# Moving every fourth state's product to GpSimd and scanning both channel halves at once in a two-layer Macaron kernel on eight cores

### What does this kernel compute?

```python
x = x + 0.5 * ffn0(layernorm(x))
x = x + mamba(layernorm(x))                  # 256 channels, 16 states
x = x + 0.5 * ffn0(layernorm(x))
x = x + 0.5 * ffn1(layernorm(x))
x = x + spectral_attention(layernorm(x))     # DFT, unit magnitudes, cumulative sum, inverse DFT
x = x + 0.5 * ffn1(layernorm(x))

def mamba(x):                                # the part that matters here
    ...                                      # in-projection, convolution, u, z, B, C
    dt = softplus(dt_lo @ W_dt.T + b_dt)
    A = -exp(A_log)                          # (256, 16)
    def step(h, dt_t, B_t, C_t, u_t):
        dA = exp(dt_t[:, None] * A)
        h = h * dA + dt_t[:, None] * B_t * u_t[:, None]
        return h, (h * C_t).sum(-1)
    y = scan(step, h0=0) + u * D_skip
    return (y * silu(z)) @ W_out.T
```

### What was edited?

For the states 3, 7, 11 and 15 of each span the scan writes to one of two new SBUF buffers `h_sb` and not over the decay in PSUM, and the product with C is done on GpSimd and not on VectorE. The decay's bank of such a state is free when its scan is done; the next decay but one no longer waits for its product. In span 0 one scan instruction over 512 elements takes both channel halves, and not one of 256 for each. To set the state to zero at the seam, `dt` of the second half's first token is overwritten with 2e28 after `dt*u` has been made, so that its decay is zero for every state; A is kept at or below -1e-26 for that, in an instruction on VectorE that takes the place of one on ScalarE. The semaphore `mult_done` becomes `mult_dve` and `mult_pool`. All of `PLAN` is a new order.

```diff
@@ -30,6 +30,7 @@
 PARTS = 3
 REAL, IMAG = DIM // 2 + 1, DIM // 2 - 1
 LN_EPS, MAG_EPS = 1e-5, 1e-8
+SEAM, SLOWEST = 2e28, 1e-26
 
 
 PAIR_ORDER = (tuple(range(PAIRS[0])), (SHARED_PAIR,) + tuple(range(EXPERTS)))
@@ -58,75 +59,76 @@
...
+POOL_EVERY, H_RING = 4, 2
 XT_SETS = 4
...
 PLAN = {
-    "prep0": (0, 46, 1, 3, 12, 11, 10, 16, 28, 21, 35, 41, 38),
...
+    "prep0": (5, 10, 6, 11, 8, 14, 7, 16, 34, 24, 39, 46, 48),
...
@@ -239,7 +241,7 @@
         return ("sp",)[0:loads] + ("act", "pool" if split_on_pool(s.t) else "dve")
     if k == "m_c":
         carries = s.span + 1 < len(SPAN_STARTS)
-        return ("dve",) + ("act",) * carries
+        return ("pool" if mult_on_pool(s.n) else "dve",) + ("act",) * carries
     if k == "yt" and s.call in LAST_CALLS:
         return ("sp", "pe", "dve")
     if k == "m_sp2":
@@ -247,6 +249,16 @@
     if k == "m_dt":
         return ("pe", "act", "dve") if relu_on_vector(s.span) else ("pe", "act")
     return PARTS_OF[k]
+
+
+def mult_on_pool(n):
+
+    return n % POOL_EVERY == POOL_EVERY - 1
+
+
+def mults(state, on_pool):
+
+    return sum(mult_on_pool(i % STATES) == on_pool for i in range(state + 1))
 
 
 def drives_on_pool(span):
@@ -507,6 +519,7 @@
         bc = sb("bc", [STATES, 2, W])
         bc_sb = sb("bc_sb", [P, BC_RING, 2, W])
         scan = sb("scan", [P, DRIVE_RING, HALVES, W])
+        h_sb = sb("h_sb", [P, H_RING, HALVES, W])
         carry = sb("carry", [P, STATES, HALVES])
 
 
...
@@ -573,6 +586,26 @@
         def bc_wait(e, s):
 
             e.wait_ge(bc_loaded[s.state % BC_RING], 16 * (s.state // BC_RING + 1))
+
+        def mult_wait(e, state):
+
+            if mults(state, False):
+                e.wait_ge(mult_dve, mults(state, False))
+            if mults(state, True):
+                e.wait_ge(mult_pool, mults(state, True))
+
+        def h_of(state):
+
+            if mult_on_pool(state % STATES):
+                return h_sb[:, (mults(state, True) - 1) % H_RING]
+            return decay[state % DECAY_RING]
+
+        def h_taken(e, state):
+
+            if mult_on_pool(state % STATES):
+                e.wait_ge(scan_done, HALVES * (state + 1))
+            else:
+                e.wait_ge(mult_dve, mults(state, False))
 
         def c_of(s):
             return bc_sb[:, s.state % BC_RING, 1, :].unsqueeze(1).to_broadcast([P, HALVES, W])
@@ -654,7 +687,7 @@
                     sp.wait_ge(bc_stored, 16 * (s.span + 1))
                     if s.state >= BC_RING:
 
-                        sp.wait_ge(mult_done, s.state - BC_RING + 1)
+                        mult_wait(sp, s.state - BC_RING)
                         sp.wait_ge(drive_ready, s.state - BC_RING + 1)
                     sp.dma_start(bc_sb[:, s.state % BC_RING, :, :],
                                  bc_dram[s.span, s.n].partition_broadcast(P)) \
@@ -793,7 +826,8 @@
                 elif k == "m_add":
 
 
-                    pe.wait_ge(mult_done, s.state + 1)
+                    pe.wait_ge(mult_pool if mult_on_pool(s.n) else mult_dve,
+                               mults(s.state, mult_on_pool(s.n)))
                     if s.n == 0:
                         if s.mc > 0:
                             pe.wait_ge(mc_free, s.mc)
@@ -957,21 +991,22 @@
                         nc.scalar.activation(a_exp[:, :, :], a_log, ACT.Exp).then_inc(a_ready, 1)
                     act.wait_ge(exp_ready, s.span + 1)
                     nc.scalar.activation(dt_log, dt_log, ACT.Ln, bias=1.0).then_inc(log_ready, 1)
-                    if s.span == 0:
-                        act.wait_ge(a_ready, 1)
-                        nc.scalar.activation(a_neg[:, :, :], a_exp[:, :, :], ACT.Copy, scale=-1.0) \
-                            .then_inc(a_ready, 1)
                 elif k == "m_c":
-                    act.wait_ge(mult_done, s.state + 1)
-                    nc.scalar.activation(carry[:, s.n, :], decay[s.state % DECAY_RING][:, :, W - 1], ACT.Copy) \
+                    if mult_on_pool(s.n):
+                        act.wait_ge(scan_done, HALVES * (s.state + 1))
+                    else:
+                        act.wait_ge(mult_dve, mults(s.state, False))
+                    nc.scalar.activation(carry[:, s.n, :], h_of(s.state)[:, :, W - 1], ACT.Copy) \
                         .then_inc(carried, 1)
                 elif k == "m_exp":
                     act.wait_ge(dt_ready, s.span + 1)
                     act.wait_ge(a_ready, 2)
                     if s.state >= DECAY_RING:
-                        act.wait_ge(mult_done, s.state - DECAY_RING + 1)
+                        h_taken(act, s.state - DECAY_RING)
                         act.wait_ge(carried, min(s.state - DECAY_RING + 1, (SPANS - 1) * STATES))
                     for h in range(HALVES):
+                        if s.state == 0 and h == 1:
+                            act.wait_ge(seam_ready, 1)
                         nc.scalar.activation(decay[s.state % DECAY_RING][:, h, :], dt[:, s.span, h, :],
                                              ACT.Exp, scale=a_neg[:, h, s.n:s.n + 1]) \
                             .then_inc(decay_ready, 1)
@@ -1132,28 +1167,44 @@
                     dve.wait_ge(relu_ready, s.span + 1)
                     dve.sem_inc(misc_free, 1)
                 elif k == "m_sp2":
+                    if s.span == 0:
+                        dve.wait_ge(a_ready, 1)
+                        ts(a_neg[:, :, :], a_exp[:, :, :], -1.0, -SLOWEST, ALU.mult, ALU.min) \
+                            .then_inc(a_ready, 1)
                     dve.wait_ge(log_ready, s.span + 1)
                     dve.wait_ge(relu_ready, s.span + 1)
                     tt(dt[:, s.span], dt_relu, dt_log, ALU.add).then_inc(dt_ready, 1)
                     if not drives_on_pool(s.span):
                         dve.wait_ge(dt_ready, s.span + 1)
                         tt(dtu[:, s.span], dt[:, s.span], u[:, s.span], ALU.mult).then_inc(dtu_ready, 1)
+                    if s.span == 0:
+
+                        dve.wait_ge(dtu_ready, 1)
+                        nc.vector.memset(dt[:, 0, 1, 0:1], SEAM).then_inc(seam_ready, 1)
                 elif k == "m_scan":
                     dve.wait_ge(decay_ready, HALVES * (s.state + 1))
                     dve.wait_ge(drive_ready, s.state + 1)
                     if s.span > 0:
                         dve.wait_ge(carried, (s.span - 1) * STATES + s.n + 1)
-                    for h in range(HALVES):
-                        h_out = decay[s.state % DECAY_RING][:, h, :]
+                    drive = scan[:, s.state % DRIVE_RING]
+                    if mult_on_pool(s.n) and mults(s.state, True) > H_RING:
+                        turn = mults(s.state, True) - H_RING
+                        dve.wait_ge(mult_pool, turn)
+                        dve.wait_ge(carried, min(s.state - H_RING * POOL_EVERY + 1, (SPANS - 1) * STATES))
+                    if s.span == 0:
+                        both = decay[s.state % DECAY_RING].rearrange("p h t -> p (h t)")
                         nc.vector.tensor_tensor_scan(
-                            h_out, h_out, scan[:, s.state % DRIVE_RING, h, :],
-                            carry[:, s.n, h:h + 1] if s.span else 0.0, ALU.mult, ALU.add) \
-                            .then_inc(scan_done, 1)
-                elif k == "m_c":
+                            h_of(s.state).rearrange("p h t -> p (h t)"), both, drive.rearrange("p h t -> p (h t)"), 0.0,
+                            ALU.mult, ALU.add).then_inc(scan_done, HALVES)
+                    for h in range(HALVES if s.span else 0):
+                        nc.vector.tensor_tensor_scan(
+                            h_of(s.state)[:, h, :], decay[s.state % DECAY_RING][:, h, :], drive[:, h, :], carry[:, s.n, h:h + 1],
+                            ALU.mult, ALU.add).then_inc(scan_done, 1)
+                elif k == "m_c" and not mult_on_pool(s.n):
                     dve.wait_ge(scan_done, HALVES * (s.state + 1))
                     bc_wait(dve, s)
                     tt(scan[:, s.state % DRIVE_RING], decay[s.state % DECAY_RING],
-                       c_of(s), ALU.mult).then_inc(mult_done, 1)
+                       c_of(s), ALU.mult).then_inc(mult_dve, 1)
                 elif k == "m_gate":
 
                     dve.wait_ge(mc_full, s.mc + 1)
@@ -1244,6 +1295,11 @@
                     tt(scan[:, s.state % DRIVE_RING], dtu[:, s.span],
                        bc_sb[:, s.state % BC_RING, 0, :].unsqueeze(1).to_broadcast([P, HALVES, W]),
                        ALU.mult).then_inc(drive_ready, 1)
+                elif k == "m_c":
+                    pool.wait_ge(scan_done, HALVES * (s.state + 1))
+                    bc_wait(pool, s)
+                    tt(scan[:, s.state % DRIVE_RING], h_of(s.state), c_of(s), ALU.mult) \
+                        .then_inc(mult_pool, 1)
                 elif k == "a_pow":
                     pool.wait_ge(sq_ready, s.span + 1)
                     pairs = power[:, :, :, 1:1 + IMAG]
```

(16 more changed lines are left out.)

### What did one profiled run look like?

One profiled execution on the slowest core, in us unless ns is written; L12 is line 12 of the kernel. 1 busy time (PEld: TensorE's weight loads), 2 busy tenths in 40 slices (PEclk: granted clock), 3 DMA queues, 4 the chain that ended last, 5 costly groups with the idle time before them and its releaser, 6 DMA issues.

```text
span 279.5 us, 4524 instructions; the slowest of 8 cores (275.2 to 279.5 us)
## 1 busy us (share of the span) xinstructions
PE 238.1 (85%) x1398; PEld 192.3 (69%) x1398; DVE 178.4 (64%) x474; ACT 160.0 (57%) x324; POOL 138.0 (49%) x124
## 2 busy tenths in 40 slices
PE   7599999934727749979989999993999999999995
PEld 5598887823304306747738899982999898879994
DVE  1566547446998889999997356344397354865331
ACT  3457566997569862978745534454634467334450
POOL 2007453959726586249720535462227606470562
PEclk9759999995895986999999999999599999999999
DMA  3864531272542422244000000000000000000001
GB/s 67 276 170 137 174 114 38 62 243 62 142 129 69 133 111 78 77 108 118 1 1 2 0 2 0 0 4 0 0 2 1 0 2 1 1 2 0 2 1 38
DMA packets 9512, 16.56 MB, mean 59 GB/s; under 512 B 1288, under 2 KB 2832, under 8 KB 9360
## 3 DMA queue, kind: packets, MB, share of 16 engines
q1 hardware_dynamic: 9488, 16.27, 19.7%
HBM read 15.94 MB, written 0.33 MB: 58 GB/s over the span
## 4 chain that ended last, share of the span: by engine, by line
PE 52%; DVE 15%; ACT 14%; issue 10%; DMA 3%; POOL 3%; SPq 1%; ACTq 0%; DVEq 0%; POOLq 0%
PE y L752 15%; PE flow L673 10%; PE flow L674 9%; PE flow L675 9%; DVE decay L1148 7%; ACT decay L975 4%; PE misc L726 3%; DVE scan L1155 3%; DMA x<-x_dram 3%; POOL val L1235 2%; ACT xn L868 1%; PE m_c L689 1%; PE misc L706 1%; ACT L975 1%; DMA bc_sb<-bc_dram 1%
## 5 line engine op out<-in xcount | busy, mean ns | idle before, releaser
L1235 POOL TENSOR_TENSOR val<-val,spread_w 128x512 f32<-128x512 f32 x56 | 71.7, 1290 | 78.2 <-ACT spread_w L890 50.1
L673 PE MATMUL flow<-xt_hi,w_hi 128*128 128x256 f32 x240 | 78.5, 327 | 4.2 <-DVE w_lo L1002 2.7
L674 PE MATMUL flow<-xt_lo,w_hi 128*128 128x256 f32 x240 | 69.7, 290 | 0.0
L675 PE MATMUL flow<-xt_hi,w_lo 128*128 128x256 f32 x240 | 69.5, 290 | 0.0
L752 PE MATMUL y<-val,w_down 128*128 128x256 f32 x240 | 60.9, 383 | 0.8 <-POOL val L1235 0.6
L1084 DVE TENSOR_TENSOR val<-val,flow 128x512 f32<-128x512 f32 x56 | 38.1, 686 | 33.5 <-PE flow L675 22.4
L673 PEld LDWEIGHTS flow<-xt_hi,w_hi 128*128 128x128 f32 x240 | 47.6, 198 | 8.3 <-DVE xt_lo L1025 5.4
L674 PEld LDWEIGHTS flow<-xt_lo,w_hi 128*128 128x128 f32 x240 | 47.7, 199 | 0.6 <-issue 0.2
L752 PEld LDWEIGHTS y<-val,w_down 128*128 128x128 f32 x240 | 42.0, 190 | 8.1 <-POOL val L1235 2.2
L675 PEld LDWEIGHTS flow<-xt_hi,w_lo 128*128 128x128 f32 x240 | 47.4, 198 | 0.0
L898 ACT ACTIVATE val<-flow 128x512 f32<-128x512 f32 x60 | 35.0, 597 | 21.2 <-PE flow L675 13.5
(11 more groups left out here) (150 smaller groups left out, 293.0 us busy)
## 6 DMA issues: line engine op xcount, KB each, us to landing
bc_sb<-bc_dram SPq DMA_DIRECT2D x32, 256.0 KB, 3.4
stage<-split_dram SPq DMA_DIRECT2D x15, 256.0 KB, 4.8
w_down<-down_dram SPq DMA_DIRECT2D x1, 1152.0 KB, 7.9
w_down<-down_dram SPq DMA_DIRECT2D x1, 768.0 KB, 10.3
sel<-sel_dram SPq DMA_DIRECT2D x1, 288.0 KB, 8.4
stage<-split_dram SPq DMA_DIRECT2D x1, 264.0 KB, 5.9
proj<-proj_dram SPq DMA_DIRECT2D x1, 257.5 KB, 3.4
x<-x_dram SPq DMA_DIRECT2D x2, 128.0 KB, 5.0
```

What stands on the lines that cost most here:

```text
L673: nc.tensor.matmul(out, w[0], xs[0], start=True, stop=False)
L674: nc.tensor.matmul(out, w[0], xs[1], start=False, stop=False)
L675: return nc.tensor.matmul(out, w[1], xs[0], start=False, stop=True)
L1235: tt(v, v, spread_of(s), ALU.mult).then_inc(cb_pool, 1)
```

### What were the times without the change?

| what | us |
|---|---|
| median of 3 runs | 283.12 (282.47 to 286.01) |
| the profiled execution | 281.25 |
| span of its slowest core (core 2) | 279.5 |
| spans of all cores | 275.2 to 279.5 |
| TensorE busy | 238.1 (85%) |
| VectorE busy | 178.4 (64%) |
| ScalarE busy | 160.0 (57%) |
| GpSimd busy | 138.0 (49%) |

### Did it help?

Slower: a run takes 0.75% more time than it did.

The changed kernel takes 284.56 us in the median, against 285.14 us for the kernel before in the same rounds; both medians hold executions in which one die ran at a lower clock, so the ratio is taken over the others: 1.0075, with a 95% interval of 1.004 to 1.011. The change makes the kernel 0.75% slower, about 2.1 us. The profiled execution took 284.56 us (281.25 before); the spans of its cores are 277.4 to 282.8 us (275.2 to 279.5 before).

The account below looks back on a forecast made before the run. VectorE was taken to bound the scans, TensorE the end from about 150 us. Span 0's 4.0 us, perhaps 1 from span 1 and about 0.6 from decay banks made 5.6: 283.1 to 277.5 us, range 272.5 to 283.0.

Parts of the forecast that it names:

- VectorE sets the pace where the scans stand: Scans of both spans: VectorE 9.0 of 10 us busy at 80 us, 9.4 at 110 us; TensorE sets the end from about 150.
- 1 us was to come through: Span 1: of 2.7 - 0.6 = 2.1 us saved, nearly full TensorE lets perhaps 1 us through.
- Eight products at 0.685 us each: Both spans' scans: eight products leave VectorE for GpSimd, taking 8 x 0.685 = 5.5 us off VectorE.
- One long scan saves 0.14 us over two short ones: Span 0: 32 scans of 0.682 us become 16 of an estimated 1.23 us, saving 2.2 us.
- The 0.3 us that were set against it: VectorE, counted in span 0's share: a memset and the small A instruction give back some 0.3 us.
- Span 0 gives 4.0 us, and they reach the end whole: Span 0's scans: 2.7 + 2.2 - 0.3 - 0.6 = 4.0 us, reaching the end whole as later expert calls start earlier.
- The last state's product on GpSimd was to add 0.6 us: Path to the gate: the last state's product, on GpSimd, makes it 0.6 us longer in each span.
- The 0.6 us that decay banks coming free earlier were to bring: Scans' 4.0 us of waiting for ScalarE: decay banks free earlier may take off about 0.6 us.
- The later expert calls start that much earlier, and are as long as before: Expert calls after span 0: they start earlier by span 0's share, so its 4.0 us should reach the end whole.
- GpSimd has room, and its in-order queue was the strongest way to a slower time (287 us): GpSimd: room later, full at 60 us; products waiting for scans hold up drives, costing VectorE 10.2 us; slower had chance 0.07.
- the 3 us that were allowed for it: Whole kernel: the new order may move the forecast time by 3 us either way.

### Why was the prediction wrong?

277.5 us were forecast, 5.6 below the kernel before; the change is 0.75% (1.004 to 1.011) slower than it. The main cause is a loss that was not counted: in the changed kernel TensorE's half clock falls on the first products of the third expert call, and the stretch between the two gates, the gating products that end the scans of span 0 and of span 1, with that call in it, takes 46.9 us and not 44.6. With 36 products of zeros that kept TensorE at work around the gate of span 0, the clock was full in that call, the stretch took 44.8 us, and the kernel came to 1.0006 of the kernel before (0.9966 to 1.0045). The same filler in the kernel before gave 1.0029 (0.9992 to 1.0066), no gain. So the clock explains about 0.7% (0.2 to 1.2 if the two intervals are put together), as much as the whole measured loss. One program alone shows it too, the long scan in the old order: on a core where the half clock fell on the call's products the gates were 47.4 us apart, and 44.4 on one where it did not.

The other part is a gain that was counted too high: about 4.0 us were to come off span 0's scans, and 1.5 came. Whether the change would be a small gain at full clock is open. The filler that gave the clock back delays the third call by 0.9 us itself, and no run kept the clock up without it.

Point by point:

**VectorE sets the pace where the scans stand.** Right for span 0: from the first scan to the gate VectorE's busy time fell from 37.4 to 35.7 us and its idle time stayed 6.2 (medians of the cores), so what left VectorE came off the time. Four products taken off it, with nothing else changed but their places, were 2.2 us there (44.4 to 42.2 us). For span 1, where 1 us was to come through since TensorE was seen to be nearly full (9.4 of 10 us busy), nothing shows in the changed kernel's time. With filler, at full clock, VectorE was idle 3.1 to 4.5 us in the third call and not 1.7, so most of what it was spared became idle time. But the call itself was shorter there: 27.9 us from its first product to its last copy on seven of eight cores, against 28.9 in the kernel before, and 28.4 in the new order with all products on VectorE, on the two cores whose clock was full. So at full clock 0.5 to 1 us stands in the call, part of which may be due to the state of span 1 that went ahead of the gate; a later first product (10.1 us behind the gate with filler, 9.0 before) takes it away again.

**Eight products at 0.685 us each.** The price was a little high. These instructions overlap. In the kernel before, core 2 (start, length, engine, line, names, count):

```profile
72.33 1.27 DVE L1148 TENSOR_TENSOR_SCAN decay<-decay,scan 128x256 f32<-128x256 f32 x2
73.64 0.69 DVE L1155 TENSOR_TENSOR scan<-decay,bc_sb 128x512 f32<-128x512 f32 x1
74.25 1.27 DVE L1148 TENSOR_TENSOR_SCAN decay<-decay,scan 128x256 f32<-128x256 f32 x2
```

From the start of the product to that of the next scan are 0.61 us (74.25 - 73.64). Four of them make 2.4 us, eight 4.9, and not 5.5.

**One long scan saves 0.14 us over two short ones.** This term was mis-sized. The length of the long scan was estimated right, at 1.23 us; what it replaces was not. Two scans in a row take 1.27 us together, as the first and third of these rows show, since the second starts before the first has ended; they do not take twice 0.682. The saving is 0.05 us each, 0.8 us for sixteen, and not 2.2. The long scan alone, in the old order, gave 1.0033 (0.9981 to 1.0085). The 0.3 us that were set against it, for a memset and the small instruction with A, came from no row: the two took 0.06 and 1.10 us in the changed kernel, ahead of the first scan, and VectorE then waited for ScalarE.

**Span 0 gives 4.0 us, and they reach the end whole.** Four products (2.4) and sixteen scans (0.8) make 3.2 us, and in the changed order two states of span 1 stand ahead of the gate and not one, four scan instructions for 2.75 us where two took 1.39. The last state's product on GpSimd was to add 0.6 us; VectorE, with two states of span 1 to do, waited 0.3 us for it at the gate. That leaves 3.2 - 1.4 - 0.3 = 1.5, which is what was measured. The 0.6 us that decay banks coming free earlier were to bring do not show, as VectorE's idle time stayed the same. The state that the order moved ahead of the gate is work that the third call no longer has beside it, but that call's time is TensorE's, as above.

**The later expert calls start that much earlier, and are as long as before.** This step failed worst: the sum has no term for TensorE's clock. The third call starts on a TensorE that is at half clock. One program shows what that costs: with the long scan alone in the old order, three cores had the low clock on the call's first products for 6.8 us and took 40.7 us for the call, five had it earlier and took 37.7 to 38.5, and from gate to gate two of them differed by 3.0 us. The traces show what TensorE did before the fall: it had little work (1.29 of 4 us before, 1.97 of 4 after). They also show that before the change the low stretch was over when the call began. Why it falls later is open: in the profiled executions it stands on the call's products on six of eight cores in the new order with all products on VectorE, and on three with the long scan alone in the old one, so the products on GpSimd are not needed for it. Where it falls is what differs, and not how much there is of it: the mean granted clock of a core, in the median over ten executions and more, is 0.935 after and 0.932 before. The Trainium skill tells how such waits of TensorE are paid for, in TensorE: Matmul & The Clock Gate, section "HAM oscillation — how this bites in real kernels": stretches in which TensorE waits bring the half clock back, and the next stretch of products pays for it. The trace agrees: 19 products in 4 us at a granted clock of 0.50, and 36 in 4 us at 1.00 with filler.

One core of eight does not fit. In the profile of the changed kernel core 1 had no low stretch there, and its call yet took 40.4 us: GpSimd waited 4.92 us for a transfer with B and C, so that its instructions behind it came late, and TensorE then stood idle 1.25 us for one of GpSimd's products and 1.32 us for one `cb`. So on one core in eight GpSimd's queue did what the clock did on seven.

**GpSimd has room, and its in-order queue was the strongest way to a slower time (287 us).** As the cause of this result it is not borne out. With all products on VectorE in the new order the kernel took 1.0144 (1.008 to 1.0208), with eight on GpSimd 1.0075 (1.004 to 1.011): they look like a gain of 0.7%, and span 0's scans are 2.2 us shorter with them. The same eight products in the old order took the kernel to 1.028 (1.0214 to 1.0346), 291.57 us, but not by the step that was named. A product was to wait in the queue for its scan; on each core GpSimd waited for a scan only once, for 1.3 to 1.8 us. What the traces show there is that the products stand behind other work of GpSimd, and start 23.4 us behind their scans in sum (15.1 in the changed kernel, medians), that TensorE waits to add them, and that six taps of the convolution on VectorE take 5.9 us and not 2.9, their lengths added up, beside GpSimd's instructions. No run took these apart.

The new order is not free: with the long scan and all products on VectorE it took 1.0144, the old one 1.0033 (0.9981 to 1.0085), a difference of 1.1% or 3 us, within the 3 us that were allowed for it. The eight places that the products took in that run were chosen by hand, so part of the 1.1% may be those places. Two parts of it are seen in the traces: the low clock stands on the third call's products on six of eight cores and not on three, and the call's first product comes 10.1 us behind the gate and not 9.0, as a small instruction of VectorE ahead of it is held up by GpSimd (below).

### What carries over to other kernels?

What a cheaper instruction is worth is read from start to start in the timeline and not from its length, and its worth ends where another engine sets the pace. Before a stage is made shorter, look at the granted clock of TensorE around it: a stage that left TensorE little to do was followed here by a stretch at half clock, and whether that stretch fell on idle time or on the next dense products was worth 3.0 us here between cores of one program. Where it falls on them, a few products of zeros in the idle stretch are a quick test of it; where the clock was full already, they cost time (46.2 us for the stretch, against 44.6).

### What did the runs show of the hardware that was not expected?

**VectorE and GpSimd hold each other up, on instructions of VectorE with two inputs in SBUF.** The instruction that makes `shift` for the third call's normalization, 128x2 elements, in the kernel before, core 2; then the same and GpSimd's run of drives in the kernel after, core 6.

```profile
110.36 0.15 DVE L1018 SCALAR_TENSOR_TENSOR shift<-moments,rstd 128x2 f32<-128x2 f32 x1
```

```profile
109.62 1.25 DVE L1053 SCALAR_TENSOR_TENSOR shift<-moments,rstd 128x2 f32<-128x2 f32 x1
...
108.37 6.17 POOL L1295 TENSOR_TENSOR scan<-dtu,bc_sb 128x512 f32<-128x512 f32 x5
```

Two elements for each partition take 1.25 us where they took 0.15, about as long as one of GpSimd's five instructions in a row (6.17 / 5 = 1.23 us), on all eight cores, and they lie on the way to the third call. On core 2 of the kernel after, six taps of the convolution took 4.46 us and not 2.46 as on core 6, since GpSimd's products fell on them:

```profile
77.53 4.46 DVE L1159 SCALAR_TENSOR_TENSOR work<-x_in,vec,work 128x256 f32<-128x256 f32 x6
...
78.95 1.37 POOL L1278 TENSOR_TENSOR w_lo<-stage,w_hi 128x512 fp32r<-128x512 f32 x1 [1.81 <-ACT w_hi L898]
80.28 1.44 POOL L1301 TENSOR_TENSOR scan<-h_sb,bc_sb 128x512 f32<-128x512 f32 x1
```

GpSimd pays as well: 1.37 and 1.44 us, against 1.27. The Trainium skill states this in SBUF — State Buffer, section "Who interferes with whom": of two instructions that need the ports that VectorE and GpSimd share, one waits until the other is done. The trace agrees, with 0.15 to 1.25 us on `shift` and 0.48 to 1.5 us on a tap. No run took this away by itself. Ahead of the third call the changed order makes up for most of it: the call's first product comes 0.2 to 0.3 us later than before on six cores, and 1.2 us on two, so on most cores it is a minor part of the 2.3 us that the stretch between the gates lost. In span 0's scans it costs where it happens: with two slow taps on core 2 and one on core 3 of the changed kernel, the stretch from the first scan to the gate took 44.9 and 43.7 us, and 41.9 to 43.0 on the six cores without. The kernel before had such a long `shift` too (1.23 us, at 182.7 us on core 2), but in a later call.
